# Expert tiles: row transposes three tiles ahead, down products two behind, and two TensorE signals a tile

### What is the reference?

```python
# layer 0: one expert of 8 a token, 512 hidden features
h = _layernorm(x) * (1 + cb) + sb
probs = softmax(h @ w_router); sel = argmax(probs); wgt = probs[sel]
for e in range(8):
    y = relu(h @ w1[e] + b1[e]) @ w2[e] + b2[e]
    out = out + (sel == e) * wgt * y
x = x + gb * out
# layer 1: two experts of 8 a token, 448 hidden features, gates normalised over the two
for e in range(8):
    hid = silu(h @ w1[e].T) * (h @ w3[e].T)
    out = out + hid @ w2[e].T * gates[:, e:e + 1]
x = x + gb * out
```

### Which lines change?

TensorE's order in the steady loop becomes: up products of tile s, down products of tile s - 2, transpose of tile s + 3. The transposes of tiles 0, 1 and 2 stand ahead of the first up products. Six gathers are ahead, the ring of y has four buffers, and the rings of the transposed rows, of the weight copies and of the hidden tile have three. One semaphore (step_mm) counts transposes and covers the down products just ahead of them, and one (up_mm) is signalled at the end of all up products, so that TensorE signals twice a tile, not four times. ScalarE and VectorE copy weights two tiles ahead, and VectorE forms the hidden tile of s ahead of copying weights. The waits that have only moved to the new names or ring sizes are partly cut below.

```diff
-AHEAD = 4
-YR = 3
+AHEAD = 6
+YR = 4
+DEEP = 3
+ROWS_AHEAD = 3
+DOWN_BEHIND = 2
...
-        hgt = [buf(f"f_hgt{q}_", [P, P]) for q in range(2)]
-        w_now = [buf(f"f_w_now{q}_", [P, 2, F // (1 if layer else 2)]) for q in range(2)]
+        hgt = [buf(f"f_hgt{q}_", [P, P]) for q in range(DEEP)]
+        w_now = [buf(f"f_w_now{q}_", [P, 2, F // (1 if layer else 2)]) for q in range(DEEP)]
         sil = [buf(f"f_sil{q}_", [P, 4, P]) for q in range(2)] if layer else None
-        hidt = [buf(f"f_hidt{q}_", [P, 4, P]) for q in range(2)]
+        hidt = [buf(f"f_hidt{q}_", [P, 4, P]) for q in range(DEEP)]
...
-        (hgt_mm, hgt_ready, low_mm, up_mm, low_ready, hid_ready, down_mm, y_ready, sil_ready, x_ready, out_done
+        (step_mm, hgt_ready, up_mm, low_ready, hid_ready, y_ready, sil_ready, x_ready, out_done
          ) = (semaphore("f_" + n) for n in (
-             "hgt_mm", "hgt_ready", "low_mm", "up_mm", "low_ready", "hid_ready", "down_mm", "y_ready", "sil_ready",
-             "x_ready", "out_done"))
+             "step_mm", "hgt_ready", "up_mm", "low_ready", "hid_ready", "y_ready", "sil_ready", "x_ready", "out_done"))
...
+
+        def rows_step(s):
+
+            return s + 1
+
+        def down_step(s):
+
+            return s + DOWN_BEHIND + ROWS_AHEAD + 1
...
-                    gp.wait_ge(hgt_mm, s - AHEAD + 1)
+                    gp.wait_ge(step_mm, rows_step(s - AHEAD))
...
-                if s >= 2:
-                    ve.wait_ge(up_mm, s - 1)
-                nc.vector.tensor_copy(w_now[s % 2][:, 1, :], w_second(e)).then_inc(w_b, 1)
+                if s >= DEEP:
+                    ve.wait_ge(up_mm, s - DEEP + 1)
+                nc.vector.tensor_copy(w_now[s % DEEP][:, 1, :], w_second(e)).then_inc(w_b, 1)
...
-                if s >= 2:
-                    ve.wait_ge(down_mm, s - 1)
+                if s >= DEEP:
+                    ve.wait_ge(step_mm, down_step(s - DEEP))
...
             def result(s, e):
 
-                ve.wait_ge(down_mm, s + 1)
+                ve.wait_ge(step_mm, down_step(s))
...
             ve.wait_ge(sb["experts_in"][layer], 16 * sb["experts_loads"][layer])
-            before, e = None, expert(0)
-            weights(0, e)
+            near = [expert(0)]
+            weights(0, near[0])
+            near.append(expert(1))
+            weights(1, near[1])
             for s in range(S):
-                if s + 1 < S:
-                    after = expert(s + 1)
-                    weights(s + 1, after)
-                hidden(s, e)
-                if s >= 1:
-                    result(s - 1, before)
-                before, e = e, after
-            result(S - 1, before)
+                if s + 2 < S:
+                    near.append(expert(s + 2))
+                hidden(s, near[2 if s >= 2 else s])
+                if s + 2 < S:
+                    weights(s + 2, near[-1])
+                if s >= 2:
+                    result(s - 2, near.pop(0))
+            for s in range(S - 2, S):
+                result(s, near.pop(0))
 
...
 
-                ac.wait_ge(hgt_mm, s + 1)
-                if s >= 2:
-                    ac.wait_ge(up_mm, s - 1)
-                nc.scalar.copy(hgt[s % 2][:], PS[:, s % 2, 0:P]).then_inc(hgt_ready, 1)
+                ac.wait_ge(step_mm, rows_step(s))
+                if s >= DEEP:
+                    ac.wait_ge(up_mm, s - DEEP + 1)
+                nc.scalar.copy(hgt[s % DEEP][:], PS[:, s % 2, 0:P]).then_inc(hgt_ready, 1)
 
             def gated(s):
 
-                ac.wait_ge(low_mm, s + 1)
+                ac.wait_ge(up_mm, s + 1)
                 if s >= 2:
...
-                    ac.wait_ge(up_mm, s - 1)
-                nc.scalar.copy(w_now[s % 2][:, 0, :], w_first(e)).then_inc(w_a, 1)
+                if s >= DEEP:
+                    ac.wait_ge(up_mm, s - DEEP + 1)
+                nc.scalar.copy(w_now[s % DEEP][:, 0, :], w_first(e)).then_inc(w_a, 1)
...
             def biased(s, e):
 
-                ac.wait_ge(low_mm, s + 1)
-                if s >= 2:
-                    ac.wait_ge(down_mm, s - 1)
+                ac.wait_ge(up_mm, s + 1)
+                if s >= DEEP:
+                    ac.wait_ge(step_mm, down_step(s - DEEP))
...
-            e = weights(0)
-            rows_t(0)
+            near = []
+            for s in range(2):
+                rows_t(s)
+                near.append(weights(s))
+            rows_t(2)
             for s in range(S):
-                if s + 1 < S:
-                    rows_t(s + 1)
-                    after = weights(s + 1)
+                if s + 2 < S:
+                    near.append(weights(s + 2))
+                e = near.pop(0)
                 if layer:
                     gated(s)
                 else:
                     biased(s, e)
-                e = after
+                if s + ROWS_AHEAD < S:
+                    rows_t(s + ROWS_AHEAD)
...
-                nc.tensor.transpose(PS[:, s % 2, 0:P], hg[s % AHEAD][:], ident[:]).then_inc(hgt_mm, 1)
+                nc.tensor.transpose(PS[:, s % 2, 0:P], hg[s % AHEAD][:], ident[:]).then_inc(step_mm, 1)
...
                     pe.wait_ge(ready, s + 1)
                     for c in range(4 if layer else 2):
                         last = nc.tensor.matmul(PS[0:FC, 4 + 2 * q + n, c * P:(c + 1) * P],
-                                                w_now[q][:, n, c * FC:(c + 1) * FC], hgt[q][:], start=True, stop=True)
-                    last.then_inc(up_mm if n else low_mm, 1)
+                                                w_now[s % DEEP][:, n, c * FC:(c + 1) * FC], hgt[s % DEEP][:], start=True, stop=True)
+                last.then_inc(up_mm, 1)
 
...
-                last.then_inc(down_mm, 1)
+                return last
 
             pe.wait_ge(sb["experts_in"][layer], 16 * sb["experts_loads"][layer])
             pe.wait_ge(eid_ready, 1)
-            rows_t(0)
-            before = None
+            for s in range(ROWS_AHEAD):
+                rows_t(s)
+            near = []
             for s in range(S):
-                e = pe.value_load(eid[0:1, s:s + 1], min_val=0, max_val=E - 1)
-                if s + 1 < S:
-                    rows_t(s + 1)
+                near.append(pe.value_load(eid[0:1, s:s + 1], min_val=0, max_val=E - 1))
                 up(s)
-                if s >= 1:
-                    down(s - 1, before)
-                before = e
-            down(S - 1, before)
+                if s >= DOWN_BEHIND:
+                    last = down(s - DOWN_BEHIND, near.pop(0))
+                if s + ROWS_AHEAD < S:
+                    rows_t(s + ROWS_AHEAD)
+                else:
+                    last.then_inc(step_mm, 1)
+            for s in range(S - DOWN_BEHIND, S):
+                down(s, near.pop(0)).then_inc(step_mm, 1)
```

More of the change, by code:

```diff
@@ L695, in hidden @@
                     ve.wait_ge(sil_ready, s + 1)
-                if s >= 2:
-                    ve.wait_ge(down_mm, s - 1)
+                if s >= DEEP:
+                    ve.wait_ge(step_mm, down_step(s - DEEP))
                 if layer:
-                    nc.vector.tensor_tensor(hidt[q][0:FC], PS[0:FC, 5 + 2 * q, :].rearrange("p (c n) -> p c n", c=4),
+                    nc.vector.tensor_tensor(hidt[s % DEEP][0:FC], PS[0:FC, 5 + 2 * q, :].rearrange("p (c n) -> p c n", c=4),
                                             sil[q][0:FC], ALU.mult).then_inc(hid_ready, 1)
@@ L702, in hidden @@
                     for c in range(2, 4):
-                        last = nc.vector.tensor_scalar(hidt[q][:, c, :], PS[:, 5 + 2 * q, (c - 2) * P:(c - 1) * P],
+                        last = nc.vector.tensor_scalar(hidt[s % DEEP][:, c, :], PS[:, 5 + 2 * q, (c - 2) * P:(c - 1) * P],
                                                        sb["b1"][:, bass.ds(e, 1), c], 0.0, ALU.add, ALU.max)
@@ L776, in weights @@
                 e = ac.value_load(eid[0:1, s:s + 1], min_val=0, max_val=E - 1)
-                if s >= 2:
-                    ac.wait_ge(up_mm, s - 1)
-                nc.scalar.copy(w_now[s % 2][:, 0, :], w_first(e)).then_inc(w_a, 1)
+                if s >= DEEP:
+                    ac.wait_ge(up_mm, s - DEEP + 1)
+                nc.scalar.copy(w_now[s % DEEP][:, 0, :], w_first(e)).then_inc(w_a, 1)
                 return e
             def biased(s, e):
-                ac.wait_ge(low_mm, s + 1)
-                if s >= 2:
-                    ac.wait_ge(down_mm, s - 1)
+                ac.wait_ge(up_mm, s + 1)
+                if s >= DEEP:
+                    ac.wait_ge(step_mm, down_step(s - DEEP))
                 for c in range(2):
-                    last = nc.scalar.activation(hidt[s % 2][:, c, :], PS[:, 4 + 2 * (s % 2), c * P:(c + 1) * P], ACT.Relu,
+                    last = nc.scalar.activation(hidt[s % DEEP][:, c, :], PS[:, 4 + 2 * (s % 2), c * P:(c + 1) * P], ACT.Relu,
                                                 bias=sb["b1"][:, bass.ds(e, 1), c])
@@ L885, in down @@
                 for c in range(4):
```

(19 more changed lines are left out.)

### What does the profiler show before the change?

One profiled execution on the slowest core, in us unless ns is written; L12 is line 12 of the kernel. 1 busy time (PEld: TensorE's weight loads), 2 busy tenths in 40 slices (PEclk: granted clock), 3 DMA queues, 4 the chain that ended last, 5 costly groups with the idle time before them and its releaser, 6 DMA issues. The chain is left out here.

```text
span 702.1 us, 12563 instructions
## 1 busy us (share of the span) xinstructions
PE 527.7 (75%) x3762; PEld 356.2 (51%) x3762; DVE 466.3 (66%) x1708; ACT 306.9 (44%) x498; POOL 340.5 (49%) x486
## 2 busy tenths in 40 slices
PE   6686362988046799998999899899726269999950
PEld 3345362977022334454344444444425269999950
DVE  5948855554483869998688898887286734455435
ACT  3203111543025257776467676667501034544422
POOL 2050223777366245656358555646432057776622
PEclk9798755999568659999689999999965589999985
DMA  5000440112217334555523544343246011111122
GB/s 191 0 1 0 160 171 19 51 54 47 67 41 135 70 73 105 110 140 129 117 80 95 121 87 118 84 111 71 67 185 190 0 39 47 50 51 50 43 95 108
DMA packets 88835, 59.21 MB, mean 84 GB/s; under 512 B 73025, under 2 KB 74050, under 8 KB 86882
## 3 DMA queue, kind: packets, MB, share of 16 engines
q1 hardware_dynamic: 84802, 50.27, 27.1%
q0 software_dynamic: 3968, 8.13, 4.2%
HBM read 38.21 MB, written 20.17 MB: 83 GB/s over the span
## 5 line engine op out<-in xcount | busy, mean ns | idle before, releaser
L1308 DVE CUSTOM_DVE_ANT_1 banks<-banks,a_mask 128x480 f32<-128x480 f32 (+14 forms) x480 | 190.5, 459 | 35.9 <-PE banks L1502 33.9
L1424 ACT ACTIVATE a_prob_<-banks 128x1024 f32<-128x1024 f32 x160 | 156.0, 1022 | 64.2 <-PE banks L1516 63.9
L1198 POOL TENSOR_SCALAR_AFFINE_SELECT a_prob_<-a_prob_ 128x512 f32<-128x512 f32 x128 | 81.1, 635 | 88.1 <-ACT a_prob_ L1424 88.0
L1502 PE MATMUL banks<-a_k_u_,a_q_u_ 72*128 72x512 bf16 (+15 forms) x512 | 110.0, 310 | 8.3 <-DMA a_k_u_<-scratch_k_parts 4.2
L1516 PE MATMUL banks<-a_q_u_,a_k_x_ 75*128 75x512 bf16 x320 | 104.2, 409 | 12.2 <-DMA a_q_u_<-scratch_m_rows 11.9
L1502 PEld LDWEIGHTS banks<-a_k_u_,a_q_u_ 72*128 72x128 bf16 x512 | 65.8, 149 | 79.5 <-DVE a_neg_max_ L1308 37.7
L873 PE MATMUL banks<-f_hgt,f_w_now 128*112 128x128 f32 (+1 forms) x808 | 103.4, 280 | 0.6 <-DVE f_w_now L687 0.6
L873 PEld LDWEIGHTS banks<-f_hgt,f_w_now 128*112 128x112 f32 (+1 forms) x808 | 96.7, 186 | 1.5 <-DVE f_w_now L687 1.0
L540 POOL DMA_INDIRECT f_hg<-scratch_h_rows,f_source x62 | 60.1, 970 | 66.9 <-DVE f_home L676 48.1
L1528 PE MATMUL banks<-a_prob_,a_v_g_ 128*32 128x512 f32 (+3 forms) x1024 | 91.6, 479 | 1.1 <-POOL a_prob_ L1198 1.1
L546 POOL DMA_INDIRECT scratch_back_rows<-f_y,f_home x62 | 61.0, 984 | 36.4 <-DVE f_y L713 26.5
(11 more groups left out here) (207 smaller groups left out, 669.7 us busy)
## 6 DMA issues: line engine op xcount, KB each, us to landing
a_q_u_<-scratch_q_parts SPq DMA_DIRECT2D x16, 576.0 KB
scratch_o_rows<-a_o_sb_ SPq DMA_DIRECT2D x30, 256.0 KB, 2.0
w<-in_w SPq DMA_DIRECT2D x2, 2048.0 KB, 10.3
w<-in_w SPq DMA_DIRECT2D x2, 1792.0 KB, 10.1
scratch_q_parts<-a_part_ SPq DMA_DIRECT2D x24, 128.0 KB
a_k_u_<-scratch_k_parts SPq DMA_DIRECT2D x48, 48.0 KB
scratch_h_rows<-f_h SPq DMA_DIRECT2D x8, 256.0 KB, 5.3
f_back<-scratch_back_rows SPq DMA_DIRECT2D x4, 512.0 KB, 5.3
```

Of the source, the lines that this page charges most:

```text
L1198: nc.gpsimd.affine_select(out=block_p, in_=block_p, pattern=[[0, JH], [1, P]], compare_op=ALU.is_ge, fill=0.0, base=0, channel_multiplier= ...
L1308: last = nc.vector.tensor_tensor_reduce(out=found, in0=found, in1=mask[:, :, TG - 4 * (t + 1):], scale=-1.0, scalar=-MASKED, op0=ALU.add, ...
L1424: nc.scalar.activation(prob[g % 2][:, 2 * e:2 * e + 2].rearrange("p s j t c -> p (s j) t c"), PS[:, b0:b0 + 2, :].rearrange("p s (j c t) - ...
L1502: last = nc.tensor.matmul(PS[:, a % 3, off:off + width], queries[:, g % 2, :, t], k_u[r][:, :, g % 2 * TG:g % 2 * TG + 4 * (t + 1)], start ...
```

### How long did it take before?

| what | value |
|---|---|
| time, median of 3 runs (lowest to highest) | 705.29 us (702.44 to 710.03) |
| the profiled execution's own time | 703.81 us |
| its span | 702.1 us |
| TensorE matmul busy | 527.7 us, 75% |
| VectorE busy | 466.3 us, 66% |
| ScalarE busy | 306.9 us, 44% |
| GpSimd busy | 340.5 us, 49% |
| expert loop of layer 0, first gather to start of last scatter | 115.35 to 175.62 us |
| expert loop of layer 1, first gather to start of last scatter | 563.44 to 677.58 us |

### Did it help?

The kernel now needs 1.2% more time.

The kernel with the change took 707.72 us (median of 23 runs, 700.51 to 718.14); the kernel before took 705.06 us in the same series (23 runs, 692.47 to 716.55). The ratio is 1.0121, with a 95% interval of 1.0083 to 1.0159: slower by about 1%. (The ratio compares undisturbed runs only, those within 1.5% of the kernel's fastest, which are 9 of the 23 before and 19 of the 23 after; over all runs the medians stand 0.4% and the means, 707.86 and 704.32 us, 0.5% apart.)

A forecast was written before the change was run, and what follows sets the result against it. The prediction took GpSimd to bound layer 0's expert loop and TensorE layer 1's. It summed 705.3 - 1.9 (layer 0) + 1.4 (layer 1) = 704.8 us, with a range of 701.5 to 707.8 us.

The forecast's parts named there:

- GpSimd is the limit in layer 0: Layer 0's expert loop: 45 gather and scatter steps at 1.28 us make 57.6 us of 60.27 us, leaving 2.7 us slack.
- its waits for y would shrink and give 1.9 us: Layer 0's loop: closing waits (about 1.4 us) and part of the opening wait go, a gain of 1.9 us.
- the way to the other side: Both loops: layer 0 gains nothing, each pays 1.4 us for later start and last results, 708.1 us; no separate chance given.
- the first product of layer 1 moves by 1.1 us: Start of layer 1's loop: the first product waits for the third gather, from 567.69 to about 568.8, losing 1.1 us.
- three results at the very end cost 0.3 us: End of layer 1's loop: three results instead of two come out last, one GpSimd step each, an estimated 0.3 us more.
- the pace stays and fewer signals are worth nothing: Layer 1's loop: TensorE is the limit at 2.72 us a tile with the same instructions; fewer signals priced at nothing.

### Why was the prediction wrong?

The forecast was 704.8 us, a shade under the 705.3 us before, and most likely no change. The measured median of 707.72 us lies at the edge of the range of 701.5 to 707.8 us, and the ratio of 1.0121 (1.0083 to 1.0159) says slower. In what follows a loop is the stretch from the start of a stage's first gather to the start of its last scatter: 60.27 and 114.14 us in the two layers before, 61.91 and 117.43 us after.

**The main cause is the third transpose ahead.** With the transposes two ahead and everything else as changed, the two expert loops together fell from 179.3 to 174.3 us, level with the 174.4 us before, and the kernel took 702.4 us against 702.6 us for the kernel before in the same series (ratio 1.0024, 0.9982 to 1.0067). Of the 5.1 us, 3.8 us came in layer 0 and 1.3 us in layer 1. So the level sum isn't the old kernel's two loops again: layer 0 was 2.2 us shorter than before the change and layer 1 still 2.0 us longer. The third transpose works in two places. At the start the first product waits for a third gather: in layer 0 it started 7.12 us behind the first gather, 4.25 us before the change and 5.01 us with the transposes two ahead. And where the loop of layer 0 waits for gathers, the order holds TensorE back: it waits for the rows of tile s + 3 before it works on tile s + 1, whose rows it has. When the last rows arrive, by the order in the code, TensorE still has three up and five down products to make, against two and three before and two and four with the transposes two ahead. A tile's up or down products take 0.89 us in layer 0 (starts at 168.14 and 169.03 us in the changed kernel), so that is 7.1, 4.5 and 5.3 us by estimate; measured from the last transpose to the last y are 8.0, 6.0 and 6.7 us.

**That GpSimd is the limit in layer 0 was right; that its waits for y would shrink and give 1.9 us was wrong.** This is the step that failed first. It moved two gathers ahead and took y as long ready at the end, but y depends on TensorE, whose start came later and whose backlog grew. The layer lost 1.64 us. Most of it is the opening: the wait ahead of the first scatter rose from 1.47 to 2.82 us, although two more gathers stood ahead of it. The closing waits rose from 1.4 to 1.8 us beyond the usual gaps. With the transposes two ahead the opening wait was gone and 0.4 us of the closing ones was left. The forecast did name this mechanism as the way to the other side, with GpSimd's first scatter waiting for the later first product and both loops paying 1.4 us, 708.1 us in all, and gave it little weight. Extra gathers by themselves were no gain either: in the kernel before with six gathers ahead and nothing else, layer 0's loop stayed at 60.4 us (60.3 us before), and VectorE waited 10.2 us for scatters to free a buffer of y, against 12.5 us before.

**That the first product of layer 1 moves by 1.1 us was right in kind and too small.** It moved by 1.80 us: the third transpose starts 1.30 us later than the second did before, and the product follows its transpose by 0.77 us instead of 0.27 us. These 0.50 us are the load of the expert's number: with the load ahead of the transposes the product came 0.50 us sooner. The forecast also left out the clock, which stood at 0.50 in the first products. There 16 instructions took 3.58 us, against 1.91 us behind the rise. The changed kernel made 5.0 us of products ahead of the rise, the kernel before 3.4 us; half of the 1.6 us between them, an estimate from these rows, is 0.8 us. Together that is 2.6 us, and the third product agrees: it starts 1.73 us later, and one tile's down products (0.89 us) have moved behind it. But the 0.8 us can't be put down to the change: the kernel before with six gathers ahead, whose first product starts as early as before, also made 5.0 us of products ahead of the rise, and its loop was 0.7 us longer than before.

**That three results at the very end cost 0.3 us was too small, as far as it can be told.** The rest of layer 1's 3.29 us is about 0.7 us and falls at the end: VectorE copies the first of the three results only behind the last hidden tile, and then three scatters of 1.27 us each stand in a row. That this is the cause is argued from the order: with the down products one tile behind instead of two, and so without the third result, layer 1's loop was 117.43 us as before that edit, since the last down products then waited 0.66 us for their hidden tile.

**That the pace stays and fewer signals are worth nothing was right for the steady part.** The step of layer 1 stayed at 2.75 us a tile. At the ends the combined signals may cost: with transposes two ahead, down products one behind and the load moved, layer 1's loop was still 1.4 us longer than before, with the last down products waiting 0.66 us for a hidden tile that starts only after all up products. As the six gathers alone showed 0.7 us, how much of the 1.4 us is the signals' stays open.

**Sum.** The forecast had -1.9 us in layer 0 and +1.4 us in layer 1; measured were +1.64 and +3.29 us, +4.9 us or 0.70%. The ratio says 1.21% with a lower bound of 0.83%, but over all 23 runs of each kernel the means differ by 3.5 us (0.5%) and the medians by 2.7 us (0.4%). So the loops' 4.9 us lies between the two ways to compare. The stretch between the loops has the same code and varied between 382.7 and 392.9 us over the profiled executions; whether the change adds anything outside the loops stays open.

### What carries over to other kernels?

Here looking further ahead on an in-order engine cost nothing in the steady part of layer 1, where the step stayed at 2.75 us a tile, and cost 5.1 us at the starts and ends of the two loops for one tile of lookahead more. Where a loop is paced by its feeder, ready work waits behind work whose input hasn't come. So count the inputs that the first product waits for and the products that remain when the last input arrives, and price each. And before a deeper ring is credited with a closing wait, ask who makes the result that the wait is for, and what that engine still has in front of it then.

Try a register load ahead of the instruction that waits, not behind it: behind it, it showed as about 0.5 us in each of six tiles of layer 0 (3.2 us in all), and moved ahead it made the two loops 2.3 us shorter in sum, of which up to 1.1 us may be the clock's chance in layer 1.

Before a difference of 1 us between two kernels is given a cause, look for a run with the same start: the time at half rate alone moved one loop by 0.7 us here.

### What wasn't expected of the hardware

- The rise of TensorE's clock moved by more than the first product did, and also where the product didn't move. In layer 1 the products ahead of the rise, at 0.50, lasted 3.4 us in the kernel before and 5.0 us in the same kernel with six gathers ahead, with the first product 4.25 and 4.20 us behind the first gather. With three transposes ahead they lasted 5.0 us in the changed kernel, 5.5 us with the down products one behind and 2.9 us with the load moved. The rise came 7.7 to 11.5 us behind the first gather in the eight kernels, one execution each. So of the 1.6 us gained in layer 1 by moving the load, 0.50 us is the earlier product, and the rest may be chance.
- A register load of TensorE behind a wait showed as 0.52 us of idle time, and the trace credited it to ScalarE's copy that happened to end last. It vanished when the load was moved, with that copy left where it was; TensorE's products then followed the transpose by 0.21 us.
- TensorE's step of a tile in layer 1 was 2.745 to 2.750 us in all eight kernels, whatever the order and the number of its signals.
